# A list of slots made without GpSimd, and unused products for TensorE in four waits

**Trace summary.** How to read it: one execution, slowest core, us unless ns; L and a number is a source line. 1 busy time by engine, 2 the same in 40 slices (tenths; PEclk the granted TensorE clock), 3 DMA queues, 4 the chain that set the end, 5 groups by cost and what they waited for, 6 DMA issues and landing times.

```text
span 1560.5 us, 19636 instructions
## 1 busy us (share of the span) xinstructions
PE 1182.3 (76%) x5219; PEld 727.7 (47%) x5219; DVE 811.1 (52%) x1951; ACT 717.6 (46%) x1532; POOL 662.1 (42%) x733
## 2 busy tenths in 40 slices
PE   6566677655744999966689978699997792599994
PEld 2455455434433776642334444344442352466663
DVE  2788777787563333334567735355544335343333
ACT  5444333334431444446334466555567262354543
POOL 4777777777037777750000001000001005777773
PEclk9686678666665999978799999799998995799996
DMA  8778788679010111146285400200001101011115
GB/s 215 236 227 261 231 267 267 206 233 285 23 54 14 52 50 50 49 127 207 59 173 145 100 0 1 79 30 0 0 0 67 55 1 54 24 50 51 52 51 168
DMA packets 118059, 164.48 MB, mean 105 GB/s; under 512 B 23764, under 2 KB 81256, under 8 KB 117485
## 3 DMA queue, kind: packets, MB, share of 16 engines
q0 software_dynamic: 32128, 93.24, 19.4%
q1 hardware_dynamic: 85551, 69.60, 16.3%
q10 hardware_dynamic: 288, 0.52, 0.1%
HBM read 143.68 MB, written 20.54 MB: 105 GB/s over the span
## 4 chain that ended last, share of the span: by engine, by line
PE 42%; POOL 18%; DVE 13%; DMA 10%; issue 10%; ACT 7%; SPq 1%; DVEq 0%; ACTq 0%; POOLq 0%
POOL arena L2290 7%; DVE spare L2020 5%; POOL arena_h L772 4%; DMA arena<-x_rows,sparse_index 4%; PE bank L821 4%; PE bank L1056 3%; PE bank L838 3%; PE bank L1066 3%; PE bank L1061 3%; POOL arena L945 3%; PE bank L603 3%; PE bank L597 3%; PE bank L229 3%; POOL y_rows L950 3%; PE bank L239 2%
## 5 line engine op out<-in xcount | busy, mean ns | idle before, releaser
L2290 POOL DMA_INDIRECT arena<-quad_table,index x256 | 250.5, 979 | 88.0 <-issue 73.7
L2020 DVE SCALAR_TENSOR_TENSOR spare<-arena,corner,spare 128x128 f32<-128x128 f32 x768 | 225.8, 348 | 74.3 <-ACT spare L1574 67.3
L821 PE MATMUL bank<-wbig,arena 128*128 x426 | 170.8, 510 | 0.0
L950 POOL DMA_INDIRECT y_rows<-scaled,sparse_index x142 | 144.1, 1015 | 57.9 <-issue 39.6
L945 POOL DMA_INDIRECT arena<-x_rows,sparse_index x142 | 138.0, 972 | 48.3 <-issue 35.0
L1470 PE MATMUL bank<-hid,deform_w 128*128 128x128 f32 x558 | 116.6, 396 | 42.8 <-ACT hid L1584 42.8
L838 PE MATMUL bank<-wbig,hid 128*128 (+1 forms) x994 | 134.7, 276 | 0.0
L772 POOL TENSOR_SCALAR arena_h<-arena_h 128x71 bf16<-128x71 bf16 x128 | 66.3, 534 | 157.9 <-DVE arena_h L758 153.1
L1470 PEld LDWEIGHTS bank<-hid,deform_w 128*128 128x128 f32 x558 | 108.6, 299 | 52.5 <-ACT hid L1584 52.5
L1574 ACT ACTIVATE spare<-arena,corner 128x128 f32<-128x128 f32 x256 | 85.2, 395 | 101.5 <-DMA arena<-quad_table,index 77.6
L1464 PE MATMUL bank<-ident,spare 128*128 128x128 f32 x279 | 57.5, 339 | 89.6 <-DVE spare L2020 89.5
(11 more groups left out here) (326 smaller groups left out, 2311.6 us busy)
## 6 DMA issues: line engine op xcount, KB each, us to landing
arena<-gates_dram SPq DMA_DIRECT2D x5, 2048.0 KB, 13.9
arena<-gates_dram SPq DMA_DIRECT2D x5, 1280.0 KB, 13.2
wbig<-_L_conv_embedding_inputs SPq DMA_DIRECT2D x16, 392.0 KB, 7.2
quad_table<-rowmaj SPq DMA_DIRECT2D x16, 256.0 KB, 4.8
arena<-quad_table,index POOLq DMA_INDIRECT x256, 3.8
x_rows<-rowmaj SPq DMA_DIRECT2D x16, 256.0 KB, 2.3
xpad<-y_rows SPq DMA_DIRECT2D x16, 256.0 KB, 3.9
flat<-y_rows SPq DMA_DIRECT2D x16, 256.0 KB, 4.0
```

The source lines that it names most:

```text
L821: mm = nc.tensor.matmul(ps[1 + 2 * part + j % 2][:, 0:wide], t_.x[:, j % 2], wbig[:, at], start=True, stop=True)
L950: nc.gpsimd.indirect_dma_start(out=m.y_rows, out_offset=row, in_=t_.y[:, j % SCATTER_RING], in_offset=None, bounds_check=2 * N - 1, oob_is ...
L2020: ins = nc.vector.scalar_tensor_tensor(dst, src, w, dst, ALU.mult, ALU.add)
L2290: nc.gpsimd.indirect_dma_start(out=quads(u, k), out_offset=None, in_=d.table[t // IT], in_offset=row).then_inc(d.gathered[u][k // 3], 16)
```

**Starting point.**

| what | value |
|---|---|
| time, median of three runs | 1558.66 us (1557.56 to 1563.92) |
| the profiled execution: its time, its span | 1562.35 us, 1560.5 us |
| granted TensorE clock over the span, as a share of full speed | 0.848 |
| PE, DVE, ACT, POOL busy | 76%, 52%, 46%, 42% of the span |
| multiplications on POOL (L772), 128 of them | 66.3 us, 4% of the span on the chain that ended last |
| POOL busy, granted clock, 452 to 490 us (list, layer 1) | 33.13 us, 0.50 |
| POOL busy, granted clock, 1302 to 1340 us (list, layer 7) | 33.15 us, 0.50 |
| granted clock, 396 to 406 us (last sampling tile) | 0.50 |
| granted clock, 490 to 500 us (first gather, layer 1) | 0.50 |

**Reference program.**

```
y = deform_conv(x, w_p, b_p, w_m, b_m, w)
mean = y.mean(axis=(0, 2, 3), keepdims=True)
var = ((y - mean) ** 2).mean(axis=(0, 2, 3), keepdims=True)
y = relu((y - mean) * rsqrt(var + EPS) * gamma + beta)
...
topk_probs, topk_idx = jax.lax.top_k(probs, TOP_K)      # 2 of 8 experts for each token
gates = jnp.einsum('nk,nke->ne', topk_probs, onehot)
out = jnp.einsum('ne,nec->nc', gates, y)                # y[n, e]: expert e on token n
```

**Patch.** GpSimd's multiplications go. With column `n * 8 + g`, the number `n` is multiplied in by ScalarE, an odd `g` adds 128 to the row number, and `g // 2` comes from three more sums that PE makes of `low` and `high` alone; VectorE weighs them with 2, 4 and 6. PE multiplies a group's weighted marks one group later. `chosen` is laid out by expert, and PE ranks ahead of the last four row chunks. `keep_warm` issues matmuls whose result nobody reads: two ahead of each third of the last sampling tile, four behind it, six behind the list. VectorE's norm in the first norm stage runs six chunks behind the affine step, not four.

```diff
+        def keep_warm(pe, bank, products):
+            for _ in range(products):
+                nc.tensor.matmul(ps[bank][:], centre[:], chunk(xT, NCH - 1), start=True, stop=True)
...
-        chosen = chosen_flat[:].rearrange("p (x e) -> p e x", e=E)
+        chosen = chosen_flat[:].rearrange("p (e x) -> p e x", e=E)
...
+            def flag(dst):
+                by_expert = [v.rearrange("p t e -> p e t") for v in (dst, wk)]
+                return nc.vector.tensor_tensor(by_expert[0], by_expert[1], lowest.unsqueeze(1).to_broadcast([TILE, E, nt]), ALU.is_equal)
...
-            step(nc.vector.tensor_tensor(first_pick, wk, each_expert(lowest, nt), ALU.is_equal))
+            step(flag(first_pick))
...
-            step(nc.vector.tensor_tensor(second_pick, wk, each_expert(lowest, nt), ALU.is_equal))
+            step(flag(second_pick))
...
             for i in range(NCH):
+                if i == 4:
+                    rank_pe(pe, m)
...
-            for bank, counted in ((5, t_.ones_h), (4, t_.rank_h)):
-                mm = nc.tensor.matmul(ps[bank][:].rearrange("p (e x) -> p e x", e=E), counted[:], chosen, start=True, stop=True)
-            mm.then_inc(t_.ranked.sem, 1)
+            nc.tensor.matmul(ps[5][:], t_.ones_h[:], chosen_flat[:], start=True, stop=True)
+            nc.tensor.matmul(ps[4][:], t_.rank_h[:], chosen_flat[:], start=True, stop=True).then_inc(t_.ranked.sem, 1)
...
-                nc.scalar.activation(t_.both[:, n % RING, :, 0, :], t_.high[:, n % RING], ACT.Copy, scale=t_.number[:, 0:1]).then_inc(t_.by_row.sem, 1)
-
-        def marks_pool(pool, m):
-
-            for n in range(GROUPS):
-                pool.wait_ge(*t_.marked.at(2 * (m.r * GROUPS + n) + 1))
-                for g_ in range(GROUP):
-                    ins = nc.gpsimd.tensor_scalar(t_.both[:, n % RING, g_, 1, :], t_.high[:, n % RING, g_, :], float(n * GROUP + g_), None, ALU.mult)
-                ins.then_inc(t_.by_column.sem, 1)
+                for odd in range(2):
+                    nc.scalar.activation(t_.pairs[:, n % RING, :, odd, 0, :], t_.high_pairs[:, n % RING, :, odd, :], ACT.Copy, scale=t_.number[:, odd:odd + 1])
+                nc.scalar.activation(t_.both[:, n % RING, :, 1, :], t_.high[:, n % RING], ACT.Copy, scale=float(n)).then_inc(t_.weighted.sem, 1)
...
-                pe.wait_ge(*t_.by_row.at(m.r * GROUPS + n + 1))
-                pe.wait_ge(*t_.by_column.at(m.r * GROUPS + n + 1))
-                for g_ in range(GROUP):
-                    mm = nc.tensor.matmul(ps[7][:, 0:2 * NST], t_.low[:, n % RING, g_, :], t_.both[:, n % RING, g_].rearrange("p n q -> p (n q)"),
-                                          start=n == 0 and g_ == 0, stop=n == GROUPS - 1 and g_ == GROUP - 1)
-                mm.then_inc(t_.used.sem, 1)
+                if n:
+                    weighted_pe(pe, m, n - 1)
+                for g_ in range(2, GROUP):
+                    h = g_ // 2
+                    nc.tensor.matmul(ps[7][:, (h + 1) * NST:(h + 2) * NST], t_.low[:, n % RING, g_, :], t_.high[:, n % RING, g_, :],
+                                     start=n == 0 and g_ == 2, stop=False)
+            weighted_pe(pe, m, GROUPS - 1)
+            keep_warm(pe, 6, 6)
+
+        def weighted_pe(pe, m, n):
+            pe.wait_ge(*t_.weighted.at(m.r * GROUPS + n + 1))
+            for g_ in range(GROUP):
+                mm = nc.tensor.matmul(ps[7][:, 0:2 * NST], t_.low[:, n % RING, g_, :], t_.both[:, n % RING, g_].rearrange("p n q -> p (n q)"),
+                                      start=False, stop=n == GROUPS - 1 and g_ == GROUP - 1)
+            mm.then_inc(t_.used.sem, 1)
...
-            step(nc.vector.scalar_tensor_tensor(t_.listed_i[:], ps[7][:, NST:2 * NST], float(TILE), t_.listed[:], ALU.mult, ALU.add))
+            for n, weight_ in ((2, 2), (3, 4), (4, 6)):
+                step(nc.vector.scalar_tensor_tensor(t_.listed[:], ps[7][:, n * NST:(n + 1) * NST], float(weight_ * TILE), t_.listed[:], ALU.mult, ALU.add))
+            step(nc.vector.scalar_tensor_tensor(t_.listed_i[:], ps[7][:, NST:2 * NST], float(GROUP * TILE), t_.listed[:], ALU.mult, ALU.add))
...
             for h in range(THIRDS):
+                keep_warm(pe, 0, 2)
                 pe.wait_ge(d.sampled, t * THIRDS + h + 1)
...
             mm.then_inc(d.y_ready, 1)
+            keep_warm(pe, 0, 4)
...
-            for n in range(NCH + 4):
+            for n in range(NCH + 6):
...
-                if n >= 4:
-                    norm_mult(dve, 1, n - 4)
+                if n >= 6:
+                    norm_mult(dve, 1, n - 6)
```

More of the change, by code:

```diff
@@ L94, in shape_constants @@
         "k_thresh": np.broadcast_to(TILE * np.arange(NT), (TILE, NT)).astype(f),
-        "k_number": (np.arange(TILE)[:, None] + 1).astype(f),
+        "k_number": (np.arange(TILE)[:, None] + 1 + TILE * np.arange(2)[None, :]).astype(f),
     }
@@ L506, in gates_dve @@
             if m.sparse:
-                pick = [chosen_flat[:, n * NT * E:(n + 1) * NT * E].rearrange("p (t e) -> p t e", e=E) for n in range(2)]
+                pick = [chosen.rearrange("p e (k t) -> p k t e", k=2)[:, n] for n in range(2)]
             first_pick, second_pick = (pick[n][:, 0:nt] for n in range(2))
+            def flag(dst):
+                by_expert = [v.rearrange("p t e -> p e t") for v in (dst, wk)]
+                return nc.vector.tensor_tensor(by_expert[0], by_expert[1], lowest.unsqueeze(1).to_broadcast([TILE, E, nt]), ALU.is_equal)
             revb = rev[:].unsqueeze(1).to_broadcast([TILE, nt, E])
@@ L666, in metaformer @@
         t_.rank, t_.count = sb("sparse_rank", [TILE, TILE]), sb("sparse_count", [TILE, TILE])
-        t_.thresh, t_.number = sb("sparse_thresh", [TILE, NT]), sb("sparse_number", [TILE, 1])
+        t_.thresh, t_.number = sb("sparse_thresh", [TILE, NT]), sb("sparse_number", [TILE, 2])
         load("const", t_.rank[:], a["k_rank"])
@@ L684, in metaformer @@
         t_.both = arena_h[:, RING * GROUP * (TILE + NST):RING * GROUP * (TILE + 3 * NST)].rearrange("p (r g n q) -> p r g n q", r=RING, g=GROUP, n=2)
+        t_.pairs = arena_h[:, RING * GROUP * (TILE + NST):RING * GROUP * (TILE + 3 * NST)].rearrange("p (r h o n q) -> p r h o n q", r=RING, h=GROUP // 2, o=2, n=2)
+        t_.high_pairs = arena_h[:, RING * GROUP * TILE:RING * GROUP * (TILE + NST)].rearrange("p (r h o q) -> p r h o q", r=RING, h=GROUP // 2, o=2)
         t_.rows = rowmaj[:].rearrange("p u t c -> p (u t c)")[:, 0:2 * CH].rearrange("p (u t c) -> p u t c", u=2, t=TPC)
@@ L1016, in sparse_pe @@
             rows_sparse_pe(pe, m)
-            rank_pe(pe, m)
             list_pe(pe, m)
@@ L1040, in sparse_pool @@
         def sparse_pool(pool, m):
-            marks_pool(pool, m)
             tiles_pool(pool, m)
@@ L1310, in metaformer @@
         t_.scaled0, t_.scaled1, t_.summed = Signal(d.bn_ready, 0), Signal(d.relu_done, NCH), Signal(g.emb_used, EMB_N // EMB_GROUP)
-        t_.by_row, t_.by_column = Signal(g.perb, 1), Signal(g.perb_sb, 1)
+        t_.weighted = Signal(g.perb, 1)
         t_.paired = Signal(v0.conv_used, CREDIT + NCH)
```

**Outcome.** The edit saved 3.0% of the run time.

The kernel with the change took 1513.66 us (median of four runs, 1512.03 to 1514.59) against 1560.12 us for the kernel before beside it: a ratio of 0.9699, 95% interval 0.9676 to 0.9723. The profiled execution has a span of 1512.2 us where that of before has 1560.5 us.

What follows compares the result with a forecast made beforehand. The prediction took GpSimd's 64 chained multiplications (35.6 us per list stage) to bound the kernel where the change acts most. Its terms: 1558.7 - 42 - 2 + 5 - 5 = about 1515 us, range 1503 to 1530, chance of faster 0.95.

Steps and rivals of the forecast that it cites:

- The list: Both list stages: VectorE sets the rate instead of GpSimd; list to first index 19 us, not 38; additions cost 0.8 us.
- The ranking: Ahead of the list in each layer: contiguous one-hot and earlier ranking save some 2.5 us.
- The products behind the lists: Six in each list's wait: PE held up 0 to 3 us, first tiles at high clock, gain 1 us a layer.
- The products in the last sampling tile: Last sampling tile: three pairs lie on PE's path, about 5 us lost after what the higher clock returns.
- The sign: Last sampling tile: the unused products make it slower, by about 5 us.
- Statistics and norm: Behind the last tile: four products fit the 4.96 us wait, later norm fills 4.28 us VectorE idle; together 5 us gained.
- The sum: Whole kernel: 1558.7 - 42 (lists, ranking) - 2 (behind lists) + 5 (tile) - 5 (statistics, norm) = about 1515 us.

**Why the prediction was right in the time and missed in some terms.**

The forecast was 1515 us; 1513.66 us was measured. **The main cause is the list made without GpSimd.** With that part alone the kernel before became 2.66% faster (ratio 0.9734), of 3.01% for the whole change, and with every unused product taken out the gain was the same as with them (0.9696 against 0.9699).

- **The list.** Forecast: VectorE, which marks the groups, sets the rate in place of GpSimd, and from list to first index 38 us become 19, less 0.8 us for more additions. Right in the mechanism, a little small in the size: from the first mark to the first gather, the additions included, 39.2 us became 19.3 in both layers, 39.8 us in all where the forecast had about 36. A group takes 1.80 us, not 2.0, because VectorE begins a mark before the one ahead has ended, as it did in the kernel before, where the second mark of a group begins 0.71 us after a first mark of 0.79 us; ScalarE's three products take 1.62 us and wait 0.28 us for VectorE. The clock played no part: the granted clock was 0.50 in the list before and after, and in a run where it was 0.79 the list took 16.0 us instead of 17.0. The Trainium skill, page "GPSIMD Engine Reference", section "4.1 Engine selection", sends elementwise work on a tile to VectorE, but calls GpSimd roughly line-rate where there is one input, as in these multiplications. The trace agrees that GpSimd was the wrong place and not with the second part at this size: a product of 71 columns took 0.53 us there, where ScalarE took 0.66 us for one of 568.
- **The ranking.** Forecast 2.5 us a layer. From the copy of the logits to the first mark, 16.0 us became 14.1 in both layers, 1.9 us. The matmuls, started earlier on a contiguous one-hot, and one multiplication (1.06 to 0.69 us) won more than this, but the one-hot is now written in strides: its two comparisons went from 0.42 to 0.63 and 0.61 us, and the operation that reads it back from 0.42 to 0.59.
- **The products behind the lists.** Forecast 1 us a layer through first tiles at the high clock, with PE held up by 0 to 3 us. GpSimd's first scatter waits for the first tile's result, and it follows the first gather 2.1 us (layer 1) and 1.8 us (layer 7) sooner than in the kernel after with every unused product left out; the granted clock between the two is 1.00 against 0.65 and 0.68. PE's first transpose of a gathered tile came 1.0 us later for it in layer 1 and no later in layer 7. The last scatter of the stage is still 2.2 and 1.7 us sooner, 3.9 us where the forecast had 2.
- **The products in the last sampling tile.** Forecast: PE waits for ScalarE's copies there, not for samples, so the products lie on the path and cost about 5 us. The sign was right. Against the profiled execution of before the tile grew from 13.6 to 15.8 us, 2.2 us. The step that failed is that the tile without products was taken to run always at the low clock. Of five profiled executions without products in the tile, two ran it at 0.50 (13.6 and 12.8 us), while three were at the high clock for all or most of it and took 9.5, 9.6 and 10.0 us. Against those the products cost 6 us. The Trainium skill, page "TensorE: Matmul & The Clock Gate", section "What's actually happening", says that activity releases the throttle and that the point of the rise varies from run to run. The traces agree with the first where the products run, with 0.91 to 0.96 in three executions; the second they show in the middle of a kernel too, as the same instructions without products ran at 0.50 in one execution and at 1.00 in another.
- **Statistics and norm.** Forecast 5 us from four products and the later norm. Of the 48.2 us from the tile's last copy to the first mark 5.1 went, of which 1.9 are the ranking, so 3.2 us. The two parts add up. VectorE's first norm came 12.7 us after the copy before and comes 11.0 us after it now: 1.7 us by the four products, as all four profiled executions with them have 11.0 and the four without have 11.8 to 13.5. From its first norm to its last 16.9 us became 15.5: 1.3 us by the later norm, as the three executions without it have 16.9 and the five with it 15.5, with or without products. The two were given more than they hold.
- **The sum.** The forecast terms add up to 44 us; the stages above to 49 (39.8 + 3.8 + 4.7 behind the lists - 2.2 + 3.2), with a span 48.3 us shorter and a median 46.5 us lower. The list gave more than forecast, the products behind it as well, ranking and norm less, and the tile cost less than forecast in this pair of traces: the misses partly cancel, and that the time came within 1.4 us of the forecast is luck to that extent.

Taken as a whole, the unused products bring nothing that these runs can resolve. Against the profiled execution without any of them they cost 6.2 us in the tile and give back 0.9 us from there to the first mark and 3.9 us behind the lists. In the kernel before, with the later norm, they made it 0.27% slower (1.0014 to 1.0039); the last tile is where they lose, and the kernel without those six alone had the lowest median, 1506.81 us, though its interval of the ratio still touches that of the whole change. Its runs lie between 1502 and 1513 us and those of the whole change between 1512 and 1515. Whether the clock in the tile makes that spread is not shown: without any product the runs lie as close together, 1511 to 1513 us.

**What to carry to other kernels.**

Where one engine's chain of small instructions runs through a stage with every other engine waiting for it, spread its factors over engines that have slack there: the stage then falls to the next engine's rate, which can be read beforehand from its own rows. Unused products for PE's clock belong only into waits that PE doesn't end itself; ahead of work that is ready they cost their duration less what a higher clock gives back, which here was a loss of 2 to 6 us in one tile. Before the clock of a short stage is priced, look at more than one execution, since the same instructions can run at either level.

**What was not expected of the hardware.**

In the list PE is busy 11.9 of 17.0 us and the granted clock stays at 0.50, though in four lists of other executions it was 0.60 to 0.79; in the last tile with products PE is busy 10.3 of 12.0 us and the clock is 0.91. The two ranking matmuls of 512 columns took 1.06 and 1.08 us at a granted clock of 1.00 with the one-hot read in strides, and 0.61 and 0.63 us at 0.50 with it contiguous. ScalarE multiplied the same 568 columns in 0.66 us with a constant and in 0.78 us with a factor for each row.
